# A graph layer: statistics of 36 node groups taken in the edge stage, bias on VectorE and one more chunk in three passes

### Which function is being tuned?

```python
h0 = relu(plain_layernorm(x))                       # 50000 x 128, f32
xn = layernorm(h0, g1, b1)
msg = relu(xn[src] + edge_attr)                     # 12500 edges, dst sorted
aggr = segment_sum(msg, dst, 50000)
h = (1 + eps_gin) * xn + aggr
h = relu(h @ Wg1 + bg1) @ Wg2 + bg2
x1 = h0 + h
xn2 = layernorm(x1, g2, b2)
f = gelu(xn2 @ Wf1 + bf1) @ Wf2 + bf2               # hidden size 512
out = x + x1 + f
```

### Which lines change?

For the 36 first groups of the node stage, the statistics of the first layer norm are computed during the edge stage, three groups behind each of nine steps (14 to 22) and nine behind step 24, in falling order of group, so that the six x tiles loaded last are those of groups 0 to 5. The rows of x are loaded for it in the edge stage too. The reciprocal roots come from one Sqrt on ScalarE and four VectorE operations over all groups, in place of GpSimd's power per group. In the node stage these groups have no statistics of x and u. For them VectorE adds bg2 to h and TensorE leaves out the bias pass, and chunk 3 of the hidden layer is split by VectorE for three passes, last in the order of the down product. The index and first edge loads move from SyncE's queue to ScalarE's, the first gather waits for src alone, and the mask `same_before` is one operation of 512 columns behind the four equality masks instead of four of 128 columns between them.

```diff
+        READY = 36
+        READY_BEHIND = {14: 3, 15: 3, 16: 3, 17: 3, 18: 3, 19: 3, 20: 3, 21: 3, 22: 3, 24: 9}
+        def down_order(g):
+            return (2, 0, 1, 3) if is_ready(g) else DOWN_ORDER
+        def ready_turn(r):
+            return group(READY - 1 - r)
+        def ready_steps(period, stage):
+            r = 0
+            for t in range(-2, STEPS):
+                period(*(t + k if 0 <= t + k < STEPS else None for k in (2, 1, 0)))
+                for r in range(r, r + READY_BEHIND.get(t, 0)):
+                    stage(r)
+                r += t in READY_BEHIND
...
 # SyncE
-            load_indices()
-            for s in range(ER):
-                load_edges(sp, s)
...
-            for q in range(XN):
-                load_x(group(q))
+            for r in range(READY):
+                if r >= XN:
+                    sp.wait_ge(r_raw1, r - XN + 1)
+                    sp.wait_ge(r_u, r - XN + 1)
+                g = ready_turn(r)
+                sp.dma_start(xn[g.slot(XN)][:, :, :], rows_of(x, g)).then_inc(x_in[g.slot(XN)], 16)
...
 # GpSimd
-                    pool.wait_ge(index_in, 16 * 4)
+                    pool.wait_ge(index_in, 16)
+                if s == STEPS - 1 and j == 0:
+                    pool.wait_ge(last_in, 16)
...
-                if norm:
+                if norm and not is_ready(norm):
                     g = norm
-                    pool.wait_ge(n_var2, g.done())
+                    pool.wait_ge(n_var2, own(g))
...
 # ScalarE
+            nc.scalar.dma_start(src_i[:, 0:STEPS - 1, :], src[0:whole].rearrange("(s p j) -> p s j", p=P, j=TILES)).then_inc(index_in, 16)
+            nc.scalar.dma_start(dst_i[:, 0:STEPS - 1, :], dst[0:whole].rearrange("(s p j) -> p s j", p=P, j=TILES)).then_inc(dst_in, 16)
+            for s in range(ER):
+                load_edges(nc.scalar, s)
...
-            edge_turns(edge_period)
+            def ready_u(r):
+                g = ready_turn(r)
+                act.wait_ge(r_neg, r + 1)
+                if r >= 2:
+                    act.wait_ge(r_raw2, r - 1)
+                for j in range(TILES):
+                    last_u = nc.scalar.activation(u[g.slot(2)][:, j, :], xn[g.slot(XN)][:, j, :], ACT.Relu, bias=neg_all[:, g.low, j:j + 1])
+                last_u.then_inc(r_u, 1)
+            ready_steps(edge_period, ready_u)
+            act.wait_ge(r_var, READY)
+            nc.scalar.activation(root_all[:, :, :], var_all[:, :, :], ACT.Sqrt).then_inc(r_root, 1)
...
 # VectorE, edge stage
-                    last_same.then_inc(es_same, 1)
+                    last_same.then_inc(es_equal, 1)
+                    dve.wait_ge(es_equal, s + 1)
+                    own = same[k][0:parts, :, :].rearrange("p i q -> p (i q)")
+                    own = bass.AP(own.tensor, own.offset, [own.ap[0], [ROWS + P, TILES], [1, parts]]).bitcast(f32)
+                    nc.vector.tensor_tensor(same_before[k][0:parts, :, 0:parts], own,
+                                            before[0:parts, 0:parts].rearrange("p (o q) -> p o q", o=1).to_broadcast([parts, TILES, parts]), ALU.mult).then_inc(es_same, 1)
...
+            def ready_stat(r):
+                g = ready_turn(r)
+                dve.wait_ge(x_in[g.slot(XN)], 16 * (r // XN + 1))
+                for j in range(TILES):
+                    last_raw = nc.vector.bn_stats(raw1[:, j, :], xn[g.slot(XN)][:, j, :])
+                last_raw.then_inc(r_raw1, 1)
+                if r >= 1:
+                    ready_u_stat(r - 1)
...
+                nc.vector.tensor_scalar(neg_all[:, g.low, :], mv1[:, :, 0], -1.0, None, ALU.mult).then_inc(r_neg, 1)
...
+            dve.wait_ge(r_root, 1)
+            nc.vector.reciprocal(guess_all[:, :, :], root_all[:, :, :]).then_inc(r_guess, 1)
...
 # VectorE, node stage
+                if mlp and 1 <= mlp.low <= READY:
+                    g = mlp.after(-1)
+                    dve.wait_ge(n_gelu, g.done(HC))
+                    if g.low >= 1:
+                        dve.wait_ge(n_used, g.done(HC, back=1))
+                    nc.vector.tensor_copy(hT_hi[:, 2, :], hT[:, 3, :]).then_inc(n_hi3, 1)
+                    dve.wait_ge(n_hi3, g.done())
+                    nc.vector.tensor_tensor(hT_lo[:, 2, :], hT[:, 3, :], hT_hi[:, 2, :].bitcast(f32), ALU.subtract).then_inc(n_lo3, 1)
-                if norm:
+                if norm and not is_ready(norm):
                     dve.wait_ge(n_u, norm.done())
                     for j in range(TILES):
...
+                if gin and is_ready(gin):
+                    dve.wait_ge(n_h, gin.done())
+                    h_flat = h[gin.slot(2)][:, :, :].rearrange("p j f -> p (j f)")
+                    nc.vector.tensor_tensor(h_flat, h_flat, bg2_tiles[:, :], ALU.add).then_inc(n_hb, 1)
...
 # TensorE
-                if c < SPLIT:
+                if c == 3 and is_ready(g):
+                    pe.wait_ge(n_lo3, g.done())
+                    nc.tensor.matmul(ps_y[:, :], wf2_hi[:, 2, :], hT_hi[:, 2, :], start=first, stop=False)
+                    nc.tensor.matmul(ps_y[:, :], wf2_lo[:, 2, :], hT_hi[:, 2, :], start=False, stop=False)
+                    nc.tensor.matmul(ps_y[:, :], wf2_hi[:, 2, :], hT_lo[:, 2, :], start=False, stop=last).then_inc(n_used, 1)
+                elif c < SPLIT:
...
-                    nc.tensor.matmul(ps_g[:, :], ones[:, :], bg2_parts[:, :], start=True, stop=False)
+                    if not is_ready(g):
+                        nc.tensor.matmul(ps_g[:, :], ones[:, :], bg2_parts[:, :], start=True, stop=False)
```

More of the change, by code:

```diff
@@ L155, in gnn_layer @@
         XR, XN, TB = 4, 6, 4
+        READY = 36
+        READY_BEHIND = {14: 3, 15: 3, 16: 3, 17: 3, 18: 3, 19: 3, 20: 3, 21: 3, 22: 3, 24: 9}
+        assert READY % XN == 0 and sum(READY_BEHIND.values()) == READY and READY < GROUPS
+        var_all = sb("var_all", [P, READY, 2 * TILES])
+        root_all = sb("root_all", [P, READY, 2 * TILES])
+        guess_all = sb("guess_all", [P, READY, 2 * TILES])
+        r_all = sb("r_all", [P, READY, 2 * TILES])
+        neg_all = sb("neg_all", [P, READY, TILES])
+        mv2_all = sb("mv2_all", [P, READY, TILES, 2])
         xn = [sb(f"xn{k}", [P, TILES, P]) for k in range(XN)]
@@ L182, in gnn_layer @@
         hT = sb("hT", [P, HC, ROWS])
-        hT_hi = sb("hT_hi", [P, SPLIT, ROWS], f32r)
-        hT_lo = sb("hT_lo", [P, SPLIT, ROWS], f32r)
+        hT_hi, hT_lo = same[0], same[1]
         yT = sb("yT", [P, ROWS])
@@ L235, in group, with is_ready, split_parts, own @@
             return Turn(q, 12, lap, low)
+        def is_ready(g):
+            return g.low < READY
+        def down_order(g):
+            return (2, 0, 1, 3) if is_ready(g) else DOWN_ORDER
+        def split_parts(c):
+            return 2 if c == 3 else c
+        def own(g, back=0):
+            return g.done(back=back) - READY
+        def x_count(g):
+            return g.done_in_slot(XN) + (0 if g.low < XN else 0) + 16 * (READY // XN - 1)
+        def ready_turn(r):
+            return group(READY - 1 - r)
         def parts_of(s):
@@ L491, in gelu @@
                 act.wait_ge(n_psh, g.done(HC) - (HC - 1 - c))
-                if g.low >= 1 and c < SPLIT:
+                if c == 3 and 1 <= g.low <= READY:
+                    act.wait_ge(n_lo3, g.done(back=1))
+                elif g.low >= 1 and c < SPLIT:
                     act.wait_ge(n_gelu_lo, g.done(SPLIT, back=1) - (SPLIT - 1 - c))
                 elif g.low >= 1:
-                    act.wait_ge(n_used, g.done(HC, back=1) - (HC - 1 - DOWN_ORDER.index(c)))
+                    act.wait_ge(n_used, g.done(HC, back=1) - (HC - 1 - down_order(g.after(-1)).index(c)))
                 nc.scalar.activation(hT[:, c, :], ps_h[c % 3][:, :], ACT.Gelu, bias=bf1_all[:, c:c + 1]).then_inc(n_gelu, 1)
@@ L511, in period @@
                     g = gin
-                    act.wait_ge(n_r12, g.done())
+                    if is_ready(g):
+                        act.wait_ge(r_done, 1)
+                    else:
+                        act.wait_ge(n_r12, own(g))
                     if g.low >= 2:
@@ L532, in period @@
                     g = mean
-                    act.wait_ge(n_neg1, g.done())
+                    if is_ready(g):
+                        if g.low == 0:
+                            act.wait_ge(r_raw2, READY)
+                        act.wait_ge(x_in[g.slot(XN)], x_count(g))
+                    else:
+                        act.wait_ge(n_neg1, own(g))
                     if g.low >= 2:
@@ L537, in period @@
                     for j in range(TILES):
-                        last_u = nc.scalar.activation(u[g.slot(2)][:, j, :], xn[g.slot(XN)][:, j, :], ACT.Relu, bias=neg1[g.slot(2)][:, j:j + 1])
+                        last_u = nc.scalar.activation(u[g.slot(2)][:, j, :], xn[g.slot(XN)][:, j, :], ACT.Relu,
+                                                      bias=neg_all[:, g.low, j:j + 1] if is_ready(g) else neg1[g.slot(2)][:, j:j + 1])
```

(91 more changed lines are left out.)

47 lines of the change are left out of this document (28 added, 19 removed).

### What did one profiled run look like?

How to read it: one execution, slowest core, us unless ns; L and a number is a source line. 1 busy time by engine, 2 the same in 40 slices (tenths; PEclk the granted TensorE clock), 3 DMA queues, 4 the chain that set the end, 5 groups by cost and what they waited for, 6 DMA issues and landing times.

```text
span 1265.4 us, 23888 instructions
## 1 busy us (share of the span) xinstructions
PE 1081.8 (85%) x5766; PEld 869.8 (69%) x5766; DVE 1063.1 (84%) x5129; ACT 900.9 (71%) x1967; POOL 1083.7 (86%) x1095
## 2 busy tenths in 40 slices
PE   1877764354049999999999999999999999999998
PEld 1877764354037777777777777777777777777775
DVE  3999983437069999999999999999999999999992
ACT  1333321112049999999999999999999999999995
POOL 5777888886659999999999999999999999999995
PEclk7888897666569999999999999999999999999999
DMA  8996443333321222222222222222222223222310
GB/s 289 410 373 138 72 62 51 38 40 30 27 65 65 88 89 88 86 90 86 91 85 92 85 91 86 92 84 93 85 92 76 101 76 101 76 101 76 101 59 34
DMA packets 79309, 125.31 MB, mean 99 GB/s; under 512 B 16333, under 2 KB 30285, under 8 KB 79170
## 3 DMA queue, kind: packets, MB, share of 16 engines
q1 hardware_dynamic: 58636, 105.31, 24.1%
q0 software_dynamic: 17600, 13.12, 7.4%
q10 hardware_dynamic: 2934, 5.35, 1.3%
HBM read 65.29 MB, written 58.46 MB: 98 GB/s over the span
## 4 chain that ended last, share of the span: by engine, by line
PE 69%; POOL 11%; DVE 8%; issue 6%; DMA 3%; ACT 1%; SPq 0%; DVEq 0%; POOLq 0%; ACTq 0%
PE ps_h L902 21%; PE ps_y L917 13%; POOL aggregate_table L383 10%; PE ps_g L963 7%; PE ps_zy L884 7%; PE ps_y L912 4%; PE ps_y L913 4%; PE ps_y L914 4%; PE ps_x L884 3%; DMA aggregate_table<-sums,where_i 2%; PE ps_a L948 2%; PE ps_a L950 2%; PE ps_a L949 2%; PE ps_g L960 2%; POOL xs L369 1%
## 5 line engine op out<-in xcount | busy, mean ns | idle before, releaser
L496 ACT ACTIVATE hT<-ps_h,bf_all 128x512 f32<-128x512 f32 x392 | 271.2, 693 | 2.2 <-PE ps_h L902 1.1
L399 POOL TENSOR_TENSOR hT_lo<-hT,hT_hi 128x512 fp32r<-128x512 f32 x196 | 245.8, 1273 | 3.6 <-ACT hT_hi L501 3.6
L429 POOL TENSOR_SCALAR xn<-x,neg,r 128x128 f32<-128x128 f32 x392 | 196.4, 513 | 20.1 <-POOL r L423 20.1
L416 POOL TENSOR_TENSOR r<-var,neg_half 128x8 f32<-128x8 f32 x98 | 162.0, 1653 | 53.1 <-DVE var L770 53.1
L383 POOL DMA_INDIRECT aggregate_table<-sums,where_i x100 | 161.2, 1612 | 49.5 <-issue 28.5
L917 PE MATMUL ps_y<-hT,wf 128*128 128x512 f32 x392 | 200.4, 593 | 1.3 <-ACT hT L496 1.3
L902 PE MATMUL ps_h<-xT_hi,wf_hi 128*128 128x512 f32 x392 | 172.0, 439 | 0.6 <-DVE xT_lo L753 0.6
L827 DVE SCALAR_TENSOR_TENSOR z<-w,r,tab 128x128 f32<-128x128 f32 x392 | 124.2, 375 | 42.7 <-DMA tab<-aggregate_table 42.1
L902 PE MATMUL ps_h<-xT_hi,wf_lo 128*128 128x512 f32 x392 | 154.9, 395 | 0.0
L902 PE MATMUL ps_h<-xT_lo,wf_hi 128*128 128x512 f32 x392 | 154.0, 393 | 0.0
L501 ACT ACTIVATE hT_hi<-ps_h,bf_all 128x512 fp32r<-128x512 f32 x196 | 134.3, 685 | 0.0
(11 more groups left out here) (125 smaller groups left out, 2739.7 us busy)
## 6 DMA issues: line engine op xcount, KB each, us to landing
aggregate_table<-fill_rows SPq DMA_DIRECT2D x25, 1024.0 KB, 12.5
xn<-x_dram SPq DMA_DIRECT2D x98, 256.0 KB, 3.0
tab<-aggregate_table SPq DMA_DIRECT2D x98, 256.0 KB, 2.8
out_dram<-y SPq DMA_DIRECT2D x98, 256.0 KB, 2.0
attr<-edge_attr_dram ACTq DMA_DIRECT2D x20, 256.0 KB, 2.9
aggregate_table<-sums,where_i POOLq DMA_INDIRECT x100, 3.4
attr<-edge_attr_dram SPq DMA_DIRECT2D x4, 256.0 KB, 5.2
xs<-x_dram,src_i POOLq DMA_INDIRECT x64, 6.2
```

Source lines behind the costliest of these rows:

```text
L399: nc.gpsimd.tensor_tensor(hT_lo[:, c, :], hT[:, c, :], hT_hi[:, c, :].bitcast(f32), ALU.subtract).then_inc(n_gelu_lo, 1)
L416: nc.gpsimd.tensor_tensor(r12[k][:, :], var12[k][:, :], neg_half[:, :], ALU.pow).then_inc(n_r12, 1)
L429: last_xn2 = nc.gpsimd.tensor_scalar(xn2[g.slot(2)][:, j, :], x2[g.slot(2)][:, j, :], neg3[:, j:j + 1], r3[:, j:j + 1], ALU.add, ALU.mult)
L496: nc.scalar.activation(hT[:, c, :], ps_h[c % 3][:, :], ACT.Gelu, bias=bf1_all[:, c:c + 1]).then_inc(n_gelu, 1)
```

### How fast was the old version?

| what | value |
|---|---|
| time, median of 3 (lowest, highest) | 1268.66 us (1267.34 to 1269.78) |
| profiled execution, its own time | 1267.12 us |
| its span in the profile | 1265.4 us |
| busy over the span: PE, PEld, DVE, ACT, POOL | 85%, 69%, 84%, 71%, 86% |
| 600 to 800 us: PE, DVE, ACT, POOL busy | 200.00, 189.40, 184.70, 185.00 us |
| 200 to 250 us: PE, DVE, ACT, POOL busy | 17.84, 20.43, 7.45, 41.16 us |
| granted TensorE clock, 380 us to the end | 1.00 |
| 150 to 362 us: VectorE's waits for gathered rows | 51.9 + 12.3 us |

### Did it help?

Slower: a run takes 2.8% more time than it did.

The changed kernel takes 1304.23 us (median of 4, 1303.63 to 1305.62) against 1268.58 us: the ratio is 1.0275, 95% interval 1.0261 to 1.0290. It is 36 us slower. The profiled execution has a span of 1301.9 us against 1265.4 us.

The account below looks back on a forecast made before the run. It took a loop across the engines, 8.95 us a group, as the node stage's bound, not TensorE's 8.66; at 8.9 instead of 9.05 us, 5 us gained, edge stage even: 1263 us, between 1254 and 1272.

Parts of the forecast that it names:

- The way to be slower that I named: Edge stage: statistics overfill VectorE's idle time, first z 10 us late, node stage gains nothing: 1276 us; slower had chance 0.20.
- 1.1 us of parts: Node stage, VectorE: making the third chunk's high and low parts adds 1.1 us between GELU 3 and the variance.
- 4.4 us: Node stage: VectorE's estimated time from the end of GELU 3 to the variance, instead of 3.85 us.
- The loop over two groups: Node stage round: ScalarE 6.25, VectorE 4.4, GpSimd 5.8, TensorE 1.4 us; 17.9 us for two groups, 8.95 us each.
- 1.4 us: Node stage: TensorE's two split chunks, after GpSimd's low parts, add 1.4 us to the round of two groups.
- 0.6 us more and 0.5 us less: Node stage, VectorE before the variance: bias adds 0.6 us, dropped statistics save 0.5 us, and most of a wait goes.
- TensorE's saving: Node stage, 36 of 98 groups: 0.16 + 0.23 = 0.39 us each, 14 us if TensorE stays the limit.
- it stays near 356.6 us: End of edge stage: earlier index load (some 5 us) and merged mask (0.4 us a step) keep the first z there.
- the bill for VectorE: Edge stage: 36 groups of statistics, some 3.4 us each, about 120 us, against waits of 42 and 64 us.

### Why was the prediction wrong?

The forecast was 1263 us, 5 us faster; measured were 1304.2 us, 36 us slower (ratio 1.0275). The way to be slower that I named had the whole loss in the edge stage; it holds 6 us of it, and the node stage the rest.

**The main cause of the loss is the third chunk's split on VectorE, and most of that is a collision with GpSimd.** The split makes a high part of hidden chunk 3 by a cast and a low part by a subtraction, behind the last of a group's four GELUs. With chunk 3 back in plain f32 and the old order of the down product, and the early statistics and the bias on VectorE kept, the kernel took 1269.7 us, as the kernel before (ratio 0.9998). So the split costs some 35 us. Two variations of the split, with the same number of operations, part this; three of the four kernels read or split other data:

| us, and period of the steady part | split waits for the last GELU | split's data ready a GELU earlier |
|---|---|---|
| operands in SBUF (collides) | 1304.2, 9.71 | 1301.2, 9.70 |
| first operand in PSUM (does not) | 1282.2, 9.21 | 1269.3, 8.84 |

The upper right time is of one execution. The kernel before had medians of 1268.6 to 1270.5 us beside the four, so a difference between two cells is good to some 3 us. Along the lower row, the place behind the last GELU costs 13 us. From the lower left to the upper left, the collision costs 22 us more; from the lower right to the upper right it costs 32 us by itself. The two do not add: once VectorE's subtraction sits out GpSimd's low parts, it ends 0.55 us behind them whenever it was ready. That closes a loop over one group: 0.55 us, 3.14 us on VectorE to the variance, 6.02 us on GpSimd to the end of the next low parts, 9.71 us, the measured period.

**The step that failed: "1.1 us of parts" on VectorE.** This was the price of the cast and the subtraction. I took the length of the cast and the subtraction from operations of the same size that ran beside an idle GpSimd or read PSUM. In the changed kernel they take 0.52 and 1.66 us, 2.2 us from the start of the one to the end of the other. VectorE's stretch from the last GELU to the variance is 5.4 us (602.94 to 608.33) where I had 4.4 us. With an input in PSUM the subtraction took 0.69 us at the same place. In another form of operation, with both inputs in SBUF, it took 1.67 us. The Trainium skill, SBUF — State Buffer, "Who interferes with whom", says that a VectorE instruction with two SBUF inputs contends with a GpSimd instruction that reads SBUF, and that the later one blocks until the other is done. These rows agree in the main: the subtraction ends 0.55 us behind GpSimd's low part, 0.14 us less than its own length, and GpSimd's next operation, of 1.29 us, takes 1.74 us.

**The loop over two groups was right in kind and too short.** It runs from yT, the output of the down product, over the GELUs, the split, the variance and GpSimd's low parts to the last down products and the next yT. I forecast 17.9 us, 8.95 us a group. With the split reading PSUM behind the last GELU, so without the collision, it measured 18.43 us, 9.21 us a group: ScalarE's 6.26 us was right, GpSimd's 5.83 us too, VectorE had 4.6 us instead of 4.4 us, and from the low parts to yT it is 1.75 us instead of 1.4 us. Even this loop is longer than the 9.05 us of the kernel before, so the split loses without any collision: I had the loop 0.1 us a group under the old period, and half a microsecond in eighteen turned the sign. Both misses could be read in the trace of the kernel before. Its low parts end at 709.62 us and its next yT starts at 711.40 us (702.35 and a period of 9.05 us), 1.78 us where I had 1.4 us. And 3.85 us with 1.1 and 0.6 us more and 0.5 us less is 5.05 us; the one wait in that stretch is 0.36 us, which leaves 4.7 us where I had 4.4 us.

```profile
709.33 0.69 DVE L753 TENSOR_TENSOR xT_lo<-ps_x,xT_hi 128x512 fp32r<-128x512 f32 x1 [0.36 <-ACT xT_hi L548]
```

With these two sizes the same loop is 18.5 us, 9.26 us a group, slower than 9.05 us before any collision is counted.

**Left out: the five groups where the early statistics end.** While VectorE takes statistics for groups from 36 on, it still splits chunks of earlier groups. These periods took 11.1, 12.5, 11.8, 10.8 and 10.8 us, 12 us in all over 9.05 us each, with VectorE busy 19.76 of 20 us. A pipeline five groups deep does the old and the new kind of work at once for a while; I costed the steady period only. With the split reading PSUM, so without the collision, the five took 50.8 us behind the last GELU and 50.5 us with the data early, instead of 57.0 us, so about half of the 12 us is the collision again. With the split undone they took 10.2, 9.4, 8.6, 8.8 and 9.0 us, 46.0 us in all, against 45.25 us.

**TensorE's saving was too large.** I forecast 0.39 us a group if TensorE stays the limit. With data early and from PSUM it was the limit (busy 100 of 100 us), at 8.84 us: 0.21 us saved. With the bias pass alone taken out it was 8.93 us, 0.12 us saved where a pass is 0.23 us; the plain f32 product behind took 0.97 instead of 0.86 us of the chain.

**The edge stage did not pay for itself.** The first z is the first operation of the node stage that needs the finished table. I held that it stays near 356.6 us, because an earlier index load and a merged mask give back what 36 groups of statistics cost. The first z came at 362.7 us. In the seven traces with the full change there it lies between 358.7 and 363.8 us; of the kernel before there is one trace. The earlier index load gave nothing: the first scatter then waited 6.07 us for the fill of the table and started at 94.90 us, against 94.99 us before. VectorE was not idle any more: from the last statistics to the end of the preparation it worked until 359.0 us. But the bill for VectorE was not what failed. Between 150 and 362 us its busy time rose by 73 us (100.4 to 173.6 us), and it waited 18.3 us for ScalarE's u within the statistics, some 91 us where I had 120 us. Its waits for gathered rows fell from 64.2 to 13.1 us. What came late was the last scatter, which started at 356.63 instead of 350.66 us; the first z followed 6.1 and 5.95 us behind it. Between 95 and 355 us GpSimd waited 21.3 us instead of 13.0 us for its own earlier scatters to land. With 30 of the 36 loads left out these waits were 17.0 us and the first z came at 360.9 us, inside the spread, so why the scatters land later isn't settled.

### What carries over to other kernels?

An operation's length from a stretch where GpSimd is idle holds only there: before VectorE gets an operation with two SBUF inputs, or a copy from SBUF to SBUF, look which GpSimd operations will run beside it, and price it up to the end of the one that runs, or read one input from PSUM. Where a change lengthens a path that crosses engines, add that path up round the whole pipeline and divide by the groups it spans; a result within a few per cent of the present period is no margin. And price the few periods in which old and new kinds of work overlap.

### What did the runs show of the hardware?

- A cast of 512 columns from SBUF to SBUF took 0.43 us with GpSimd not computing, and 1.43 us when it started 0.14 us after the start of a GpSimd tensor_tensor; reading PSUM it took 0.68 us in the same place, beside the same operation. So the copy collides too, though it has one input. The Trainium skill, SBUF — State Buffer, "Who interferes with whom", lists copy and cast among the operations that can enter a mode that takes the shared ports; that is in accord with these rows.
- A cast from SBUF to SBUF that started during one GpSimd tensor_tensor took 2.04 us and ended 0.29 us behind the next one: it sat out the rest of the first and the whole of the second, which kept its 1.29 us.
- Not every such pair collided by so much: four z operations (128 columns, two SBUF inputs) took 1.19 us beside GpSimd's normalisation (128 columns), and 1.28 us in the kernel before, against 1.14 us for the first four, with no computing GpSimd beside them.
- A reciprocal of 288 columns on VectorE took 1.95 us, where a scalar_tensor_tensor of the same size took 0.46 us.
